# Attention on four column groups with unsplit fp32 probabilities, and its sums by ones from pairs that GpSimd adds

## The chip, the cores and the metric

The kernel runs on eight cores of one Trainium2 chip. Each core computes two of the sixteen batch elements by itself and reads all the weights; the cores exchange nothing. The time is that of the slowest core, in microseconds on the device.

## The reference

One transformer layer with a modulated layer norm, on x of 16 x 512 x 512 with 16 heads of 32. Everything is fp32.

```python
xn = modulate(layernorm(x), shift_a, scale_a)        # shift, scale = t_emb @ wt_attn + bt_attn
q, k, v = (heads(xn @ w + b) for w, b in ((wq, bq), (wk, bk), (wv, bv)))
scores = einsum('bhqd,bhkd->bhqk', q, k) / sqrt(32)
out = einsum('bhqk,bhkd->bhqd', softmax(scores), v)
x = x + (merge(out) @ wo + bo)
xn = modulate(layernorm(x), shift_f, scale_f)
x = x + (gelu(xn @ w1 + b1) @ w2 + b2)               # w1: 512 x 2048, w2: 2048 x 512
```

## The kernel before

Matmuls run on words of type fp32r. To keep the precision of fp32, an operand is split into a rounded part (hi) and a rest (lo), and a product is three matmuls: hi by hi, hi by lo, lo by hi (`PASSES`). The order on each of the engines is written out by hand. A pass over a batch element has 64 slots `tau`; there is an opening pass (-1), then pass 0 and pass 1. A **step** here is two slots of pass 0 or 1, so steps 0 to 31 belong to the first batch element and 32 to 63 to the second.

In each step TensorE does, in this order:

- **ST** (L530): two matmuls that give the scores of one head, transposed (keys on partitions), for two key tiles, into the PSUM pair `st_pair`. They wait until ScalarE has read the pair of the step before (`full_done`). The operand `stack` holds the split q and k of a head and one row with the negative maximum of each query, so that the exponential is safe.
- **AV** (L484, L486, `attend`): values by probabilities, two steps behind. The probabilities are split into `p_hi` and `p_lo`, the values into 32 + 32 columns plus a column of ones (`VW` is 65), whose product is the sum of the probabilities. So there are two matmuls for each head and key tile, four in a step, into one bank `U` of 65 rows.
- **S** (L542): scores of a head four heads ahead, queries on partitions, into `s_pair`, for the maximum.
- Parts of a **unit** (`UNITS`, `project`): one projection of q, k, v or the output for one group of four heads, in three or four parts of three (q, k), six half-long (v) or four (o) matmuls, in the slots that the table lists. Two banks `G` alternate. ScalarE copies hi, VectorE the rest (`evacuate`).
- Turns (`TURNS`): transposes of the rows of maxima (`neg`), of the next element's normed rows (`x`), of the second norm (`f`), and the spread of the reciprocals over heads (`recip`, L513).

ScalarE computes the exponential (L762) of the pair and rounds it (L765). VectorE subtracts to get `p_lo` (L906), and takes the maximum of each S pair (L941). For each head, ScalarE copies U to `u_sb` (`copy_u`, L716), SP sends the sum to `sums` and both halves to `halves` by DMA (`heads_out`). For each group of four heads VectorE takes the reciprocal of 64x32 (L913), GpSimd splits it and adds the halves (L1131), two DMAs bring it to rows, one matmul spreads it, VectorE multiplies (`normalise`) and ScalarE and VectorE split the result into `attnT` (`attention_hi`, `attention_lo`).

SP's queue is in order as well: row of maxima (L1253, two slots after its turn), heads of the stack (`STACK_AT`, three DMAs per head), x of the other element, the weights of the second modulation (`WT_LOAD_AT`, 1 MB for each half), heads out.

After the passes comes the feed-forward part, 32 steps of twelve up and twelve down matmuls, in which the last group of heads and the second element's norm are also finished.

Of the kernel before, what the change touches and what calls it, by code (L numbers as in the profile page):

```python
# [47 lines left out]
def conditioned_layer(nc, x, condT_in, vecs, wq, wk, wv, wo, bo, wt_attn, wt_ffn, w1, w2, b2, out):  # L48
# [10 lines left out]
    VW = 2 * HD + 1  # L59
# [70 lines left out]
    p_hi = at("p_hi", [P, 4, T], p_place)  # L130
    p_lo = at("p_lo", [P, 4, T], p_place + 4 * TILE)
    p_full = at("p_full", [P, 4, T], pf_place)
    u_place = take(2 * TILE)
    u_sb = at("u_sb", [VW, 2, T], u_place)
    rows = at("rows", [P, 2, T], u_place)
    ROW = 96
    halves = at("halves", [P, 2, 2, T], halves_place)
    third_halves = at("third_halves", [P, 2, T], qkv_place + (FRING - 1) * 2 * D * 4)
# [8 lines left out]
    sums = sb("sums", [HG * 16, T // 16])  # L147
    recips = sb("recips", [HG * 16, 3, T // 16])
    head_ones_raw = sb("head_ones_raw", [P, P])
    head_ones = sb("head_ones", [P, P])  # L150
# [6 lines left out]
    v_op = sb("v_op", [P, TT, NH, VW])  # L157


    res = [xz, halves[:].rearrange("p g c t -> p (g c) t")]  # L160
    zrows = staging
    lnT, fnT = [attnT, xnT], [xnT, attnT]
    hid, hid_full = p_hi, p_full

    with ExitStack() as whole:
# [6 lines left out]
        ST, S, G, TR, U = ps[0:2], ps[2:4], ps[4:6], ps[6], ps[7]  # L172
        ACC, HB, TB = ps[0:4], ps[4:6], ps[6:8]
# [19 lines left out]
        v_ready, v_hi, v_lo = sem("v_ready"), sem("v_hi"), sem("v_lo")  # L193
# [5 lines left out]
        st_ready, full_done, exp_done, av_done = sem("st_ready"), sem("full_done"), sem("exp_done"), sem("av_done")  # L199
        split_dve, split_pool = sem("split_dve"), sem("split_pool")  # L200
        u_copied, halves_added, normed = sem("u_copied"), sem("halves_added"), sem("normed")
        halves_landed = [sem(f"halves_landed{i}") for i in range(2)]
        sum_landed = [sem(f"sum_landed{i}") for i in range(2)]
        recip_full, recip_hi, recip_done = sem("recip_full"), sem("recip_hi"), sem("recip_done")
        recip_row_landed, recip_spread = sem("recip_row_landed"), sem("recip_spread")
        head_ones_step = sem("head_ones_step")
# [19 lines left out]
        def whole_slot(t):  # L226
# [6 lines left out]
                 (0, "k", 1, 0, whole_slot(9), 40), (0, "q", 1, 0, whole_slot(10), 44), (0, "v", 1, 0, whole_slot(11), 48),  # L233
                 (0, "k", 1, 1, whole_slot(12), 53), (0, "q", 1, 1, whole_slot(13), 56), (0, "v", 1, 1, [55, 57, 59, 60], 61),
# [4 lines left out]

        TURNS = sorted([(36 if t == 8 else SUB * t + 1, "neg", (t + 2) // NH, (t + 2) % NH // 2) for t in range(0, NH, 2)]
                       + [(23, "x", 1, 0), (27, "x", 1, 1), (30, "x", 1, 2), (34, "x", 1, 3)]
                       + [(50, "f", -1, 0), (51, "f", -1, 1), (53, "f", -1, 2), (54, "f", -1, 3)]
                       + [(32, "recip", 0, 0), (46, "recip", 0, 1), (62, "recip", 0, 2), (14, "recip", -1, 3)])

        ATTN_AT = [{37: (0, 0), 51: (0, 1)}, {3: (-1, 2), 18: (-1, 3), 47: (0, 0), 54: (0, 1)}]
        RECIP_AT = {23: (0, 0), 39: (0, 1), 55: (0, 2), 7: (-1, 3)}


        STACK_LATE = {45: [(1, 0)], 47: [(1, 1)], 48: [(1, 2)], 49: [(1, 3)], 57: [(1, 4)], 58: [(1, 5)], 60: [(1, 6)]}
        STACK_AT = {-1: {45: [(1, 0)], 47: [(1, 1)], 48: [(1, 2)], 49: [(1, 3)],
                         54: [(1, 4)], 56: [(1, 5)], 60: [(1, 6)], 62: [(1, 7)]},
                    0: STACK_LATE | {12: [(0, 8)], 13: [(0, 9)], 14: [(0, 10)], 16: [(0, 11)],
# [37 lines left out]
        MOMENTS_AT, ROWS_AT = 15, {16: 0, 17: 1, 19: 2, 20: 3}  # L292
        RESID_AT = {7: 0, 13: 1, 17: 2, 21: 3}

        MOMENTS2_AT, ROWS2_AT = 44, [47, 47, 48, 48]


        UNMAXED = NH * NB - 4
# [1064 lines left out]
```

## Time and profile before

| | us |
|---|---|
| median of three runs | 461.88 (460.83 to 499.75) |
| profiled execution | 459.88 |
| its span, slowest core | 458.3 |
| spans of the eight cores | 452.7 to 458.3 |
| TensorE, VectorE, ScalarE, GpSimd busy | 427.8, 314.0, 249.2, 80.1 |
| granted clock, both dies | 0.992 and 0.991 |

The span runs from the first to the last instruction; the profiled execution's own time is 1.58 us longer. The busy time of TensorE counts matmuls with modelled ends that overlap the next one's start, so the time that a matmul takes from its engine is read from start to start.

### The profile page before, as it was taken

The numbers are of one execution on the slowest core, as the hardware profiler recorded it, in microseconds if no ns is written. First come the engines' busy times: TensorE is split into PE (matmuls) and PEld (weight loads), VectorE is DVE, ScalarE is ACT, GpSimd is POOL, SyncE is SP. The second block draws the span as 40 slices with busy tenths as digits, with TensorE's granted clock in tenths as the row PEclk, the third lists the DMA queues.
The fourth block names the chain that finished last, engine by engine and source line by source line (L and its number), as shares of the span: only waits on it lengthen the run. The fifth ranks groups of instructions, "written<-read, shape, count | busy, mean of one in ns | idle before, by whom it ended". The sixth has DMA issues, their size and how long they took to land.

```text
span 458.3 us, 7324 instructions; the slowest of 8 cores (452.7 to 458.3 us)
## 1 busy us (share of the span) xinstructions
PE 427.8 (93%) x1988; PEld 325.7 (71%) x1988; DVE 314.0 (69%) x418; ACT 249.2 (54%) x329; POOL 80.1 (17%) x77
## 2 busy tenths in 40 slices
PE   5989499998999989999988889999999999999997
PEld 5768366774677757767754457888888888888885
DVE  2455559989988889888799887764545675554423
ACT  1263168789878888787678864412224533333310
POOL 5047000620010206120021106140130011110000
PEclk9999889999999999999998999999999999999999
DMA  7945962515225353614323225712213452331002
GB/s 188 315 142 139 216 198 58 138 46 129 51 55 129 72 123 107 148 25 113 75 86 101 57 74 159 248 66 93 52 43 94 156 184 96 113 94 47 0 1 92
DMA packets 28534, 49.53 MB, mean 108 GB/s; under 512 B 6608, under 2 KB 6736, under 8 KB 28496
## 3 DMA queue, kind: packets, MB, share of 16 engines
q1 hardware_dynamic: 28496, 49.08, 37.9%
q8 instruction: 18, 0.29, 0.3%
q14 instruction: 20, 0.16, 0.1%
HBM read 29.92 MB, written 2.10 MB: 70 GB/s over the span
## 4 chain that ended last, share of the span: by engine, by line
PE 76%; DVE 7%; issue 6%; ACT 4%; SPq 3%; DMA 3%; POOL 0%; DVEq 0%; ACTq 0%; POOLq 0%
PE ps L502 18%; PE st_pair L625 9%; PE s_pair L625 9%; PE ps L446 7%; PE st_pair L530 5%; PE ps L484 5%; PE ps L399 5%; PE s_pair L542 5%; PE ps L486 5%; PE ps L456 3%; SPq L1262 2%; DVE p_lo L906 2%; DMA stack<-rows 2%; DMA xz<-x_part 1%; DVE neg_max L941 1%
## 5 line engine op out<-in xcount | busy, mean ns | idle before, releaser
L941 DVE TENSOR_REDUCE neg_max<-s_pair 128x2 f32<-128x1024 f32 x60 | 73.3, 1222 | 21.2 <-PE s_pair L542 21.1
L762 ACT ACTIVATE p_full<-st_pair 128x1024 f32<-128x1024 f32 x64 | 65.5, 1024 | 28.7 <-PE st_pair L530 26.7
L906 DVE TENSOR_TENSOR p_lo<-p_full,p_hi 128x1024 fp32r<-128x1024 f32 x64 | 77.7, 1215 | 0.7 <-ACT p_hi L765 0.6
L765 ACT ACTIVATE p_hi<-p_full 128x1024 fp32r<-128x1024 f32 x64 | 68.0, 1062 | 11.2 <-PE ps L486 2.2
L807 ACT ACTIVATE p_full<-ps,vec 128x512 f32<-128x512 f32 x32 | 22.0, 686 | 63.1 <-PE ps L502 63.1
L484 PE MATMUL ps<-p_hi,v_op 128*65 128x512 f32 x120 | 47.6, 397 | 8.0 <-ACT u_sb L716 5.0
L1044 DVE CAST p_hi<-p_full 128x512 fp32r<-128x512 f32 x32 | 14.9, 466 | 57.3 <-PE s_pair L625 54.3
L530 PE MATMUL st_pair<-stack 97*128 97x512 f32 x128 | 43.6, 422 | 7.6 <-DMA stack<-rows 6.6
L502 PE MATMUL ps<-xnT,w_ring 128*128 128x512 f32 x192 | 47.8, 395 | 1.3 <-ACT p_full L807 1.3
L625 PE MATMUL s_pair<-w_ring,p_hi 128*128 128x512 f32 x192 | 48.7, 389 | 0.0
L625 PE MATMUL st_pair<-w_ring,p_hi 128*128 128x512 f32 x192 | 48.7, 389 | 0.0
L486 PE MATMUL ps<-p_lo,v_op 128*65 128x512 f32 x120 | 47.1, 393 | 0.0
L502 PE MATMUL ps<-attnT,w_ring 128*128 128x512 f32 x192 | 46.1, 389 | 0.0
L502 PEld LDWEIGHTS ps<-xnT,w_ring 128*128 128x128 f32 x192 | 35.4, 188 | 9.9 <-issue 2.7
L625 PEld LDWEIGHTS st_pair<-w_ring,p_hi 128*128 128x128 f32 x192 | 36.0, 188 | 7.5
L502 PEld LDWEIGHTS ps<-attnT,w_ring 128*128 128x128 f32 x192 | 36.0, 188 | 7.5
L625 PEld LDWEIGHTS s_pair<-w_ring,p_hi 128*128 128x128 f32 x192 | 36.0, 188 | 7.5
L542 PE MATMUL s_pair<-stack 96*128 96x512 f32 x120 | 38.7, 404 | 0.1
L484 PEld LDWEIGHTS ps<-p_hi,v_op 128*65 128x65 f32 x120 | 16.2, 135 | 23.4 <-issue 15.9
L530 PEld LDWEIGHTS st_pair<-stack 97*128 97x128 f32 x128 | 21.5, 194 | 15.5 <-issue 12.2
L542 PEld LDWEIGHTS s_pair<-stack 96*128 96x128 f32 x120 | 22.0, 191 | 10.3 <-issue 3.8
L1121 POOL CAST recips<-recips 64x32 fp32r<-64x32 f32 x8 | 6.1, 757 | 132.5 <-DVE recips L913 132.5
(156 smaller groups left out, 622.5 us busy)
## 6 DMA issues: line engine op xcount, KB each, us to landing
stack<-staging SPq DMA_DIRECT2D x84, 128.0 KB, 2.4
raw<-w SPq DMA_DIRECT2D x32, 256.0 KB, 2.7
raw_high<-w SPq DMA_DIRECT2D x32, 256.0 KB, 2.9
halves<-u_sb SPq DMA_DIRECT2D x56, 64.0 KB, 2.0
wt_raw_attn<-wt_attn SPq DMA_DIRECT2D x4, 512.0 KB, 10.7
wt_raw_ffn<-wt_ffn SPq DMA_DIRECT2D x4, 512.0 KB, 6.7
xz<-x_part SPq DMA_DIRECT2D x2, 1024.0 KB, 7.2
stack<-staging_second SPq DMA_DIRECT2D x12, 128.0 KB, 7.5
```

What stands on the lines that cost most here:

```text
L399: last = pe.matmul(bank[:], r(attnT[:, a, g, n * P:(n + 1) * P]), r(w_o[:, c, g, :]), start=(m == 0), stop=(m == 11))
L446: last = pe.matmul(bank[:], r(w_at[kind][:, a, part, n * P:(n + 1) * P]), r(lnT[bb][:, c, part, :]), start=(part == 0 and j == 0), stop=(p ...
L484: pe.matmul(u_bank(NH * (b + rel) + h)[0:VW, :], r(v_op[:, kt, h, :]), r(p_hi[:, kt, :]), start=(kt == 0), stop=False)
L486: pe.matmul(u_bank(NH * (b + rel) + h)[0:VW, :], r(v_op[:, kt, h, :]), r(p_lo[:, kt, :]), start=False, stop=(kt == TT - 1)).then_inc(av_do ...
L502: last = pe.matmul(HB[i % 2][:], r(w1_ring[:, i % FRING, a, k, :]), r(fnT[b][:, d, k, :]), start=(k == 0 and j == 0), stop=(k == KD - 1 an ...
L530: pe.matmul(ST[e][:], r(stack[0:97, 1, t % RING, (s + e) * P:(s + e + 1) * P]), r(stack[0:97, 0, t % RING, :]), start=True, stop=True).the ...
L542: pe.matmul(s_banks(b + rel, pair)[0][e][:], r(stack[0:96, 0, h % RING, (s + e) * P:(s + e + 1) * P]), r(stack[0:96, 1, h % RING, :]), sta ...
L625: last = pe.matmul(ACC[q][:], r(hid[:, 2 * (i % 2) + a, q * P:(q + 1) * P]), r(w2_ring[:, i % FRING, d, :]), start=(c == 0 and j == 0), st ...
L762: act.activation(p_full[:, pair, :], st_pair[:], ACT.Exp, scale=SCALE).then_inc(full_done, 1)
L765: act.activation(r(p_hi[:, pair, :]), p_full[:, pair, :], ACT.Copy).then_inc(exp_done, 1)
L906: dve.tensor_tensor(r(p_lo[:, mine, :]), p_full[:, mine, :], p_hi[:, mine, :], ALU.subtract).then_inc(split_dve, 1)
L941: dve.tensor_reduce(neg_max[:, h // 2 % 2, h % 2, s:s + 2], s_banks(bb, (SUB * h + s) // 2)[1][:], AX.X, ALU.max, negate=True).then_inc(ma ...
```

## The change

- The probabilities stay unsplit in fp32. Rounding and `p_lo` go, and with them a ring `probs` of six steps takes the place of `p_hi`, `p_lo` and `p_full`.
- A step of ST now takes one key tile of **two** heads (`pair_step`, `PAIRS`), and pairs of even and odd number alternate, so that two steps in a row hold tiles of the four heads of a group.
- AV is done every second step for two steps at once: four fp32 matmuls of 128x32 by 128x512, each into its own 32 rows of `U` (a quad). The first and the last quad hold two tiles of the same two heads. Values are unsplit, 32 columns.
- GpSimd adds the probabilities of two key tiles (`add_pair`, 128x1024), 32 times. `add_keys` sums them over keys with a block of ones, four fp32 matmuls on four column groups into the bank `SUM`, twice for each group of four heads; so the sum of a head stands on the 32 rows of the head, and VectorE's reciprocal is 128x512 (`reciprocals`). The DMAs of heads, sums and reciprocals, the split of the reciprocals and the spreading matmul go; `copy_u` copies two heads (64x512) at a time.
- `SUM` takes one of the two projection banks: after the seven units of the opening all units use the one bank `G` (`unit_bank`, `bank_freed`).
- The tables of slots are written anew: units (one v unit moves from pass 0 to pass 1), turns, stack, and the first half of the modulation's weights, which SP loads at slot 63 of the opening instead of 50. Rows of maxima are turned one to two slots earlier in most places.

```diff
-        ST, S, G, TR, U = ps[0:2], ps[2:4], ps[4:6], ps[6], ps[7]
+        ST, S, G, SUM, TR, U = ps[0:2], ps[2:4], ps[4], ps[5], ps[6], ps[7]
...
+                 (0, "k", 0, 2, [0, 1, 2, 3], 4), (0, "q", 0, 2, [5, 6, 7, 8], 9), (0, "v", 0, 3, [10, 11, 12, 13], 14),
+                 (0, "k", 0, 3, [17, 18, 19, 20], 22), (0, "q", 0, 3, [24, 24, 25, 26], 27),
+                 (0, "k", 1, 0, [34, 35, 36, 37], 39), (0, "q", 1, 0, [40, 40, 41, 42], 43), (0, "v", 1, 0, [44, 45, 46, 47], 48),
+                 (0, "k", 1, 1, [49, 50, 51, 52], 56), (0, "q", 1, 1, [57, 58, 58, 59], 60),
+                 (1, "v", 1, 1, [0, 1, 2, 3], 4), (1, "k", 1, 2, [5, 5, 6, 6], 8), (1, "q", 1, 2, [9, 9, 10, 10], 11),
+                 (1, "v", 1, 2, [12, 13, 14, 14], 15), (1, "o", 0, 0, [16, 16, 17], 18),
+                 (1, "k", 1, 3, [20, 20, 21, 21], 23), (1, "q", 1, 3, [24, 24, 25, 26], 27), (1, "o", 0, 1, [28, 29, 30], 31),
+                 (1, "v", 1, 3, [32, 33, 33, 34], 35), (1, "o", 0, 2, [36, 36, 37], 38), (1, "o", 0, 3, [40, 40, 41], 42)]
+        OPENING_UNITS = 7
...
+        def pair_step(hp, kt):
+            j = SUB * (hp // 2) + kt
+            if hp % 2 == 0:
+                return j if j < 2 else 2 * j - 2
+            return 2 * j + 3 if j < 30 else 62 + j - 30
+        PAIRS = sorted([(hp, kt) for hp in range(NH) for kt in range(TT)], key=lambda pair: pair_step(*pair))
...
+        ADD_AT = {2 * pair_step(hp, 2 * part + 1) + 1: (hp, part) for hp, part in ADDS}
+        SUMS_AT = {16 * g + 16 + 8 * part: (g, part) for g in range(2 * NG) for part in range(2)}
+        COPY_AT = {16 * (hp // 2) + (24 if hp % 2 else 16): hp for hp in range(NH)}
+        RECIP_AT = {16 * g + 25: g for g in range(2 * NG)}
+        NORM_AT = {16 * g + 27: g for g in range(2 * NG)}
...
-        WT_LOAD_AT = {(-1, 50): 1, (0, 5): 0}
+        WT_LOAD_AT = {(-1, 63): 1, (0, 5): 0}
...
+                def attend(quad):
+                    for hp, kt in PAIRS[2 * quad:2 * quad + 2]:
+                        bb, g = hp // 8, hp % 8 // 2
+                        wait(pe, full_done, pair_step(hp, kt) + 1)
+                        if kt == 0:
+                            wait(pe, u_copied, hp - 1)
...
+                    for hp, kt in PAIRS[2 * quad:2 * quad + 2]:
+                        for e in range(2):
+                            q, m = 2 * (hp % 2) + e, pair_step(hp, kt)
+                            last = pe.matmul(U[HD * q:HD * (q + 1), :], v_op[:, kt, (2 * hp + e) % NH, :],
+                                             probs[:, 2 * (m % PRING) + e, :], start=(kt == 0), stop=(kt == TT - 1))
+                    last.then_inc(av_done, 1)
+
+                def add_keys(g, part):
+                    for hp in (2 * g, 2 * g + 1):
+                        wait(pe, pair_added, add_count(hp, part))
+                    if part == 0:
+                        wait(pe, recip_done, g)
...
+                    for y in range(2):
+                        for e in range(2):
+                            q = 2 * y + e
+                            last = pe.matmul(SUM[HD * q:HD * (q + 1), :], ones_quad[:],
+                                             (y_sums[:, e, :] if y else x_sums[:, part, e, :]),
+                                             start=(part == 0), stop=(part == 1))
+                    last.then_inc(sums_done, 1)
...
+                            for e in range(2):
+                                h = (2 * hp + e) % RING
+                                pe.matmul(ST[e][:], r(stack[0:97, 1, h, kt * P:(kt + 1) * P]),
+                                          r(stack[0:97, 0, h, :]), start=True, stop=True).then_inc(st_ready, 1)
+                            if m % 2 == 1 and m >= 3:
+                                attend((m - 3) // 2)
+                            if 2 * m in SUMS_AT:
+                                add_keys(*SUMS_AT[2 * m])
...
                             wait(act, st_ready, 2 * m + 2)
-                            pair_split(act, m - 2)
-                            act.activation(p_full[:, pair, :], st_pair[:], ACT.Exp, scale=SCALE).then_inc(full_done, 1)
-                            wait(act, full_done, m + 1)
-                            wait(act, av_done, 2 * m - 2)
-                            act.activation(r(p_hi[:, pair, :]), p_full[:, pair, :], ACT.Copy).then_inc(exp_done, 1)
+                            if m >= PRING:
+                                hp, kt = PAIRS[m - PRING]
+                                wait(act, av_done, (m - PRING) // 2 + 1)
+                                wait(act, pair_added, add_count(hp, kt // 2))
+                            act.activation(probs[:, mine, :], st_pair[:], ACT.Exp, scale=SCALE).then_inc(full_done, 1)
...
+                def reciprocals(group):
+                    wait(dve, sums_done, 2 * group + 2)
+                    wait(dve, normed, group)
+                    dve.reciprocal(recip[:], SUM[:]).then_inc(recip_done, 1)
...
+                def add_pair(hp, part):
+                    g, y = hp // 2, hp % 2
+                    first, second = pair_step(hp, 2 * part), pair_step(hp, 2 * part + 1)
+                    wait(pool, full_done, second + 1)
+                    wait(pool, sums_done, 2 * g - 1 + part if not y else 2 * g + part)
+                    pool.tensor_tensor(y_sums[:] if y else x_sums[:, part],
+                                       probs[:, 2 * (first % PRING):2 * (first % PRING) + 2, :],
+                                       probs[:, 2 * (second % PRING):2 * (second % PRING) + 2, :],
+                                       ALU.add).then_inc(pair_added, 1)
```

## Rows read from the trace of the kernel before

**Rows 1.** Page: granted clock by slice (tenths); shares of the chain that ended last.

```profile
PEclk9999889999999999999998999999999999999999
...
PE 76%; DVE 7%; issue 6%; ACT 4%; SPq 3%; DMA 3%; POOL 0%; DVEq 0%; ACTq 0%; POOLq 0%
```

**Rows 2.** Stages: length, each engine's busy us (xinstructions), clock, DMA, GB/s.

```profile
0.00:57.00 57.00, 42.73 (x270) 35.81 (x270) 27.59 (x48) 18.24 (x24) 20.96 (x20) 0.97 0.73 200
57.00:162.30 105.30, 101.03 (x468) 70.22 (x468) 90.44 (x103) 85.58 (x105) 14.34 (x16) 0.98 0.39 98
162.30:233.80 71.50, 69.65 (x320) 50.91 (x320) 61.53 (x65) 55.23 (x67) 13.76 (x13) 1.00 0.37 92
233.80:275.50 41.70, 34.86 (x138) 20.94 (x137) 37.78 (x54) 33.10 (x41) 4.71 (x7) 0.96 0.29 87
275.50:458.30 182.80, 179.55 (x798) 147.86 (x796) 96.71 (x150) 57.08 (x94) 26.30 (x22) 1.00 0.30 96
```

**Rows 3.** Timeline of TensorE, one dense step: start us, us, engine, line, operation.

```profile
88.71 0.71 PE L530 MATMUL st_pair<-stack 97*128 97x512 f32 x2
89.25 0.40 PE L484 MATMUL ps<-p_hi,v_op 128*65 128x512 f32 x1
...
90.17 0.62 PE L542 MATMUL s_pair<-stack 96*128 96x512 f32 x2
90.62 1.55 PE L446 MATMUL ps<-attnT,w_k 128*128 128x512 f32 x6
92.02 0.40 PE L530 MATMUL st_pair<-stack 97*128 97x512 f32 x1
```

**Rows 4.** The same view, fp32 matmuls of the opening.

```profile
16.51 1.95 PE L509 MATMUL ps<-ident 128*128 128x128 f32 x16
18.39 1.07 PE L421 MATMUL ps<-wt_raw_attn,cond_quad 128*32 128x512 f32 x8
19.39 1.38 PE L509 MATMUL ps<-ident 128*128 128x128 f32 x10
```

**Rows 5.** Groups by line: xcount, busy us, mean ns, idle before, releasers.

```profile
L906 DVE TENSOR_TENSOR p_lo<-p_full,p_hi 128x1024 fp32r<-128x1024 f32 x64 | 77.7, 1215 | 0.7 <-ACT p_hi L765 0.6
L941 DVE TENSOR_REDUCE neg_max<-s_pair 128x2 f32<-128x1024 f32 x60 | 73.3, 1222 | 21.2 <-PE s_pair L542 21.1
...
L762 ACT ACTIVATE p_full<-st_pair 128x1024 f32<-128x1024 f32 x64 | 65.5, 1024 | 28.7 <-PE st_pair L530 26.7 <-DVE p_lo L906 1.3
...
L716 ACT ACTIVATE u_sb<-ps 65x512 f32<-65x512 f32 x30 | 17.3, 576 | 3.3 <-PE ps L486 3.3
...
L889 DVE SCALAR_TENSOR_TENSOR staging<-ps,vec,staging 128x512 fp32r<-128x512 f32 x14 | 10.5, 748 | 7.0 <-ACT staging L703 6.9
...
L703 ACT ACTIVATE staging<-ps,vec 128x512 fp32r<-128x512 f32 x14 | 9.5, 678 | 2.6 <-PE ps L446 2.2 <-DMA stack<-staging 0.2
...
L1099 POOL TENSOR_TENSOR xz<-xz,bo_b 128x512 f32<-128x512 f32 x4 | 7.2, 1824 | 21.4 <-DMA xz<-x_part 21.4
...
L1116 POOL TENSOR_TENSOR w_v<-w_raw_v,w_v 128x1024 fp32r<-128x1024 f32 x2 | 4.8, 2403 | 15.4 <-DVE w_q L845 15.4
...
L913 DVE RECIPROCAL recips<-sums 64x32 f32<-64x32 f32 x8 | 2.7, 338 | 0.0
```

**Rows 6.** Timeline of all engines, end of the opening and first ST.

```profile
45.42 0.63 PE L542 MATMUL st_pair<-stack 96*128 96x512 f32 x2
...
46.16 1.23 DVE L941 TENSOR_REDUCE neg_max<-st_pair 128x2 f32<-128x1024 f32 x1 [0.68 <-PE st_pair L542]
...
48.86 0.77 SPq L1253 DMA_DIRECT2D stack<-rows  x1
...
49.74 3.85 SPq L1262 DMA_DIRECT2D stack<-staging_second  x6
...
57.00 1.19 PE L530 MATMUL st_pair<-stack 97*128 97x512 f32 x2 [6.58 <-DMA stack<-rows]
```

**Rows 7.** The same view, first turn of the second norm.

```profile
248.18 1.49 PE L572 MATMUL ps<-ident,staging 128*128 128x128 f32 x8 [0.58 <-DVE staging L994]
```

More of the change, by code:

```diff
@@ L311, in s_banks, with add_count, unit_bank @@
             return (ST, st_pair) if first and pair % 2 == 0 else (S, s_pair)
-        def u_bank(head):
-            return S[0] if head >= UNMAXED and head % 2 == 0 else U
-        def splits_on_pool(n):
-            return n % SUB in POOL_KT[n // 64]
-        def pair_split(eng, m):
-            wait(eng, split_dve, m + 1)
-            wait(eng, split_pool, sum(splits_on_pool(n) for n in range(2 * m + 2)))
+        def add_count(hp, part):
+            return ADDS.index((hp, part)) + 1
+        def unit_bank(i):
+            return SUM if i < OPENING_UNITS and i % 2 else G
         def unit_index(kind, b, n):
@@ L435, in project @@
                     _, kind, bb, n, _, _ = UNITS[i]
-                    bank = G[i % 2]
+                    bank = unit_bank(i)
                     if part == 0:
@@ new lines, in add_keys @@
+                def add_keys(g, part):
[3 more added lines that the diff above has]
+                        wait(pe, recip_done, g)
+                    if g == 0 and part == 0:
+                        wait(pe, v_copied, 2)
+                    for y in range(2):
[5 more added lines that the diff above has]
+                    last.then_inc(sums_done, 1)
@@ L509, in stay_warm @@
                         pe.matmul(bank[:, 0:P], ident[:], ident[:], start=True, stop=True)
-                def spread_recips(bb, g):
-                    wait(pe, recip_row_landed, 2 * DMA * (NG * bb + g + 1))
-                    pe.matmul(TR[:], r(head_ones[ROW:ROW + 2 * HG, :]), r(rows[ROW:ROW + 2 * HG, 1, :]),
-                              start=True, stop=True).then_inc(recip_spread, 1)
                 def one_pass(b, live):
@@ L581, in one_pass @@
                             turn_condition(1, T_TURN_AT[tau])
-                        if b == NB - 1 and tau in UP_AT:
-                            up(*UP_AT[tau])
+                        for when in (tau, tau + 0.5):
+                            if b == NB - 1 and when in UP_AT:
+                                up(*UP_AT[when])
                 pe.wait_ge(ident_done, 1)
@@ L909, in reciprocals @@
-                def reciprocals(bb, g):
-                    for i in range(2):
-                        wait(dve, sum_landed[i], DMA * (8 * bb + 2 * g + 2))
-                    wait(dve, recip_done, NG * bb + g)
-                    dve.reciprocal(recips[:, 0, :], sums[:]).then_inc(recip_full, 1)
-                def normalise(bb, g):
-                    wait(dve, recip_spread, NG * bb + g + 1)
-                    wait(dve, halves_added, NG * bb + g + 1)
-                    a = halves_for(bb, g)[:, 0, :]
-                    dve.tensor_tensor(a, TR[:], a, ALU.mult).then_inc(normed, 1)
@@ new lines, in normalise, with attention_lo @@
+                def normalise(group):
+                    wait(dve, u_copied, 2 * group + 2)
+                    wait(dve, recip_done, group + 1)
+                    heads = heads_raw[:, group % 2, :]
+                    dve.tensor_tensor(heads, heads, recip[:], ALU.mult).then_inc(normed, 1)
+                def attention_lo(group):
+                    g = group % NG
+                    wait(dve, attn_hi, group + 1)
+                    dve.scalar_tensor_tensor(r(attnT[:, LO, g, :]), heads_raw[:, g % 2, :],
@@ L1213, in load_weight @@
                     sp.dma_start(w_raw[n][:, h], W_IN[n][h]).then_inc(w_landed[n, h], DMA)
-                def recip_rows(bb, g):
-                    wait(sp, recip_done, NG * bb + g + 1)
-                    wait(sp, recip_spread, NG * bb + g)
-                    for part in range(2):
-                        sp.dma_start(rows[ROW + HG * part:ROW + HG * (part + 1), 1, :],
-                                     recips[:, 1 + part, :]).then_inc(recip_row_landed, DMA)
                 def load_fw(j):
```

326 lines of the change are left out of this document (103 added, 223 removed), and 15 rows, old and new, of tables (STACK_AT, UNITS).

## The prediction

> **What bounds the kernel now.** I read the chain that ended last first [rows 1]: TensorE has 76% of it, so the question is what TensorE does and what it waits for. The stage table [rows 2] comes next. Its first stage is the opening, up to the first ST (the score matmuls that feed the exponential). The second and third are the attention steps 0 to 31 and 32 to 52, the fourth runs from step 53 to the first down matmul, and the fifth is the feed-forward part. In the fifth, 182.8 us, TensorE is full and the change touches nothing but its first steps. The 275.5 us ahead of it are where the change acts.
>
> The TensorE timeline of a dense step [rows 3] gives the slots, from start to start, since the printed durations overlap: two ST 0.54, four AV matmuls 0.92 (0.23 each), two S 0.45, six projection matmuls 1.40 (so 0.70 for a "part" of three), the whole step 3.31. All of them are matmuls of 512 columns, so I count 0.23 for each, and 0.93 for the two ST and two S of a step. In such a step TensorE is the bound. In a step without projections VectorE is: subtracting p_lo (1.22) and the maximum (1.22) [rows 5], with the evacuations between them. The table shows it by VectorE's 90.4 us of 105.3 in the second stage.
>
> **The change part by part.** *AV and sums on TensorE.* 256 matmuls of 0.23 go, 58.9 us. Instead there are 32 quads: four fp32 matmuls, 128x32 by 128x512, each on its own column group. The trace has this very form in the condition matmuls: from 18.39 the eight records (two for each matmul) end in a slot of 1.00 when the next instruction starts at 19.39 [rows 4]. The other end is four one after another: the row ahead of it shows eight fp32 matmuls of 128 columns in 1.88 us, 0.235 each, so 0.94 for 512 columns and 3.76 for four. I take 1.00, since form, type and groups are the same. Quads 0 and 31 hold two tiles for the same two groups and cost 2.0. The sums by ones are 16 more such sets, 16 us. Together 50, 9 us of TensorE less; most of the gain in slots is eaten by the sums.
>
> A rule that speaks against this stands in the Trainium skill, "TensorE: Matmul & The Clock Gate", section "Part 3: Packing small matmuls": four tiles packed by rows were measured at 3.07 times the speed of one after another. By that a quad would be 3.76 / 3.07 = 1.22 us and the 48 sets 10 us dearer, 461; the row of 1.00 here disagrees.
>
> *VectorE and ScalarE.* 64 subtractions of p_lo (1.22 each, 78 us) go, and on ScalarE the rounding of p_hi, one per step. A step without projections then has two loops: S, maximum, S; and ST, exponential, ST. The opening shows the first without p_lo in its way: the maximum starts 0.74 after its S (45.42 and 46.16) and takes 1.23 [rows 6]; with 0.1 back to TensorE, 2.07. The second is 0.47 + 0.3 + 1.02 [rows 5] + 0.1 = 1.9. TensorE's own work in a pair of such steps is 2 x 0.93 + 1.0, plus 1.0 every second pair. So a pair needs 4.1 where two maxima, two subtractions and what lies between them took 5 to 6.
>
> *The reciprocal* becomes 128x512 where it was 64x32 in 338 ns [rows 5]. Ends: 512/32 of that, 5.4 us; or, if 0.16 us of it is fixed (my estimate), 3.1. I take 4.2, between them, as no row says which. VectorE does it behind one maximum and ahead of the next, and the one S pair waits for that. With dense steps of 3 to 4 us around it, about 0.9 us comes through, in three of the six groups of the second and third stage: 2.8 us. At 5.4 it is 2 us in all seven ahead of the feed-forward part.
>
> *GpSimd.* 32 adds of 128x1024. The nearest row, of that size, is 2.40; the slowest add beside a busy VectorE 1.82 for half of it, so 3.65 at most [rows 5]. One is due every two steps (5 to 6 us), the exponential that reuses a slot comes four steps after the second tile, the sums two and a half. I cost it at nothing: the cover is these steps. Between steps 7 and 10, four rows and the moments of the next norm sit in the same queue (about 8 us), and still the sums of step 12 come later. Without that cover each add would show 2.4.
>
> *One bank for projections* (two before). Now the next unit's first matmul waits until ScalarE (0.68) and VectorE (0.75) have emptied the bank [rows 5], and ScalarE does so behind the step's exponential: free 1.9 + 0.68 + 0.75 and a little, 3.4 us after the step's ST, 4.0 with a head copy (0.58) ahead, 2.5 for v, which VectorE no longer touches. I walked through the written slots. In 15 of 21 places TensorE gets there later anyway. In six it stands: 1.2 (v to k in step 24), 2.1 (step 28), 1.6 (step 34), 2.1 (step 36), 1.2 (step 42), and in step 2 under a wait for a DMA that is longer. Sum 8.2.
>
> *Row of maxima.* In the slots 23, 39 and 55 the turn follows its last maximum by one slot; TensorE waits 1.23 + 0.1 for it in steps 11, 19, 27, 43 and 51. *Stack.* Heads 4 and 5 of the second batch are copied after q's last half, in slot 61; from there VectorE's 3.4 us into the step, three issues (half of the 3.85 for six [rows 6]) and a landing, which I put at 2, make some 7 us, and S of step 32 stands 1.8.
>
> *The opening.* TensorE waits 6.58 us before 57.00 for the row of maxima [rows 6]. It was issued at 48.86, behind 1 MB of wt_ffn and two heads of the stack. The 1 MB goes behind the stack now, the row is turned two slots earlier, so the first ST starts when its maxima allow, at 50.7. But the same megabyte, and that of x behind it, are now ahead of the second row, which step 3 needs. Two megabytes at 200 GB/s [rows 2] are 10.5 us from some 52, so step 3, due at 58.2 by TensorE's work, stands until about 62.6: 4.4 of the 6.3 us are given back. If the order in the queue lets the row past, nothing is.
>
> *The sum by stages.* First: 50.7 (57.0 before). Second: TensorE's work is 32 x 0.93 + 16 (quads) + 6 (sums) + 28 (ten units of 2.8) + 6 (condition, turns) = 85.8; with 6.9 for loops and rows of maxima, 4.4 for the DMA, 3.3 for the bank and 1.9 for reciprocals, 102.3 (105.3). Third: in the same order 19.5 + 10 + 6 + 30.8 (eleven units, one more than before) + 0.7 = 67.0, plus 3.3 for loops and rows of maxima, 4.9 for the bank, 1.8 for the stack and 0.9 for a reciprocal, 77.9 (71.5): this stage loses. Fourth: from step 53 to the second norm's first turn, 248.18 [rows 7], it was 14.4, with two p_lo in VectorE's way; 12.3 now. From there on TensorE has six ST 2.8, three quads and one sum 4.0, four turns 2.0, 24 up matmuls 5.6, the last quad 2.0, two sums 2.0 and the third up 2.8, 21.2 in all, against 27.3: 33.4 (41.7). Fifth: 182.8 as before; the last reciprocal has a step of 5.4 us around it. Sum 447.1; the profiled execution is 1.6 above its span (459.88 to 458.3), 448.7; the median of the runs is 2.0 above that execution. Forecast: 451.
>
> **The rivals.** *The bank's handovers take over* (slower). If ScalarE's turn comes later than I walked, in the 15 places that I left at nothing, each shows its 0.68 + 0.75 = 1.43: 21.5 us, 472. It speaks for it that both engines are in order with an exponential or a maximum ahead; against it, that they lose over 1 us per step. From 1.43 per place on it decides. Chance 0.07.
>
> *The reciprocal at its long end, with the DMA as costed*: 7 x 2 us in place of 2.8, 462 at most, some 459 where the next wait hides part. Chance 0.13.
>
> *The clock.* TensorE's row of tenths shows full clock but for two places [rows 1]: after the idle 6.58 us, and near 250 us where the steps were at their thinnest. At half clock a slot doubles. The fourth stage is thinner now up to step 57 (0.93 to 1.9 of work in 1.9); if it and the wait in step 3 bring 8 us more of TensorE work to 1.2 GHz, 459. Chance 0.12.
>
> *Fewer waits than walked.* The reciprocal at 3.1 (2.8 less), the row past the megabytes (4.4), half of the bank's 8.2 (4.1): 440. Chance 0.16.
>
> *Packing falls short*, the change doesn't do what it says: anywhere from 1.00 to 3.76 for a set. At 1.2 the 48 sets cost 10 us more, 461; at 3.76 it is 580. Against it stands the row of the same form. Chance 0.03, two thirds of it near 461.
>
> **How the numbers follow.** The forecast keeps 0.49 with its own spread, 445 to 457. A measurement of this kernel can tell about 2% from no change, 9.2 us, so 452.6 and 471.1 are the lines. Some two thirds of the forecast lie under the first (0.33), with the 0.16 of the fewer waits and 0.03 of reciprocal and clock where they cost little: faster 0.52. The rest of the forecast (0.16), of reciprocal and clock (0.22) and packing near 461 (0.02): within 2%, 0.40. Handovers and serial packing: slower 0.08. The range that leaves out 2 in 10 is 439 to 462.
>
> **What would show it.** The quads: a slot of 1.00 from the first record of an AV set to the next instruction; if it is longer, the sum is wrong by 48 times that. The reciprocal's mean, and the maximum behind it. Waits of projections on the bank: VectorE's lo or ScalarE's v copy as releaser, some 8 us in all. In the opening, ST without a wait for the row, then the condition or ST of step 3 waiting for a DMA. The third stage must be longer than before and the fourth shorter by about 8 us. Wrong would be a forecast that forgets a queue: GpSimd's adds as releaser of the exponential or the sums, or stack copies that land late because they now have fewer steps.

## The result and the profile after

| | before | after |
|---|---|---|
| median of four runs, us | 461.36 (459.75 to 499.75) | 499.61 (496.67 to 501.11) |
| ratio after to before, undisturbed runs | | 1.0834, 95% interval 1.076 to 1.0908 |
| profiled execution, its span | 459.88, 458.3 | 498.62, 497.1 |

The change makes the kernel 8% slower; I had forecast 451. The 499.75 in the first column is a single run 8% above the other three; runs that stand apart like that are left out of the ratios and of the medians below. The page, as in [rows 1]:

```profile
PEclk9999999888799599898899888999999999999999
...
PE 69%; DVE 15%; issue 9%; DMA 3%; ACT 2%; DVEq 0%; SPq 0%; POOL 0%; ACTq 0%; POOLq 0%
```

TensorE's clock is below 0.9 in eleven slices, all of them among the 22 or so of the attention part; [rows 1] had three such slices, in two places. And VectorE has twice its share of the chain. The stages, with the columns and marks of [rows 2]:

```profile
0.00:51.80 51.80, 43.13 (x270) 35.76 (x270) 27.14 (x45) 17.87 (x23) 20.07 (x17) 1.00 0.70 192
51.80:179.40 127.60, 106.52 (x488) 55.49 (x489) 70.95 (x72) 49.70 (x65) 40.19 (x22) 0.89 0.29 72
179.40:268.60 89.20, 76.92 (x388) 46.35 (x388) 43.06 (x41) 30.85 (x41) 31.61 (x15) 0.94 0.31 77
268.60:312.20 43.60, 34.90 (x171) 16.45 (x169) 37.75 (x38) 23.86 (x32) 18.23 (x10) 0.88 0.19 57
312.20:497.10 184.90, 179.78 (x800) 147.63 (x796) 99.89 (x153) 53.51 (x88) 22.91 (x19) 1.00 0.28 90
```

VectorE is busy for less time than before in the second and third stage (114 us against 152), yet they take 40 us longer. I split each stage into TensorE's stands over 0.15 us, the work lost at half clock (half of the time at a granted clock of 0.5 outside these stands), and the rest, which is work at full clock with the shortest stands in it:

| stage | length before, after | stands | lost at half clock | rest |
|---|---|---|---|---|
| first | 57.0, 51.8 | 14.3, 8.5 | 0, 0 | 42.7, 43.3 |
| second | 105.3, 127.6 | 4.0, 21.1 | 2.0, 12.3 | 99.3, 94.2 |
| third | 71.5, 89.2 | 1.8, 12.3 | 0, 5.1 | 69.7, 71.9 |
| fourth | 41.7, 43.6 | 6.6, 8.6 | 1.7, 4.0 | 33.4, 31.0 |
| fifth | 182.8, 184.9 | 0, 1.8 | 0, 0 | 182.8, 183.1 |

So some 4 us of work less are paid for with 26 us more of stands and 18 us more lost to the clock. The largest stands of the attention part (engine, waiting line and what it waited for: sum, times, longest):

```profile
PE ps L562 <- DVE neg_max L924: 8.5, 6, 1.6
PE s_pair L548 <- DVE neg_max L924: 7.6, 7, 2.6
PE ps L441 <- DVE staging L888: 4.3, 2, 2.2
PE ps L575 <- DVE staging L975: 3.8, 1, 3.8
PE st_pair L534 <- ACT probs L767: 3.3, 6, 0.9
PE ps L451 <- DVE staging L888: 2.5, 3, 1.1
...
PE ps L441 <- ACT v_op L709: 2.1, 2, 1.4
```

L562 is the turn of a row of maxima, L548 is S, L441 and L451 are projections on the single bank. How a stand and the clock hang together is seen in TensorE's timeline around one such turn:

```profile
91.04 1.07 PE L477 MATMUL ps<-probs,v_op 128*32 128x512 f32 x8
92.04 0.73 PE L548 MATMUL s_pair<-stack 96*128 96x512 f32 x2
94.36 0.27 PE L562 MATMUL ps<-ident,neg_max 128*8 128x128 f32 x1 [1.58 <-DVE neg_max L924]
94.48 1.00 PE L534 MATMUL st_pair<-stack 97*128 97x512 f32 x2
95.41 1.07 PE L492 MATMUL ps<-x_sums,ones_quad 128*32 128x512 f32 x2
...
97.28 1.11 PE L548 MATMUL s_pair<-stack 96*128 96x512 f32 x2
```

and in the windows of the same stretch (the column ahead of the last two is the granted clock):

```profile
92.04:94.70 2.66, 1.08 (x8) 0.63 (x5) 1.82 (x2) 0.99 (x2) 0.00 (x0) 1.00 0.21 51
94.70:98.10 3.40, 3.40 (x12) 0.98 (x12) 0.12 (x1) 1.88 (x3) 0.57 (x1) 0.50 0.01 1
98.10:101.00 2.90, 2.90 (x16) 2.36 (x15) 2.44 (x2) 0.59 (x1) 1.81 (x1) 1.00 0.01 3
```

The quad at 91.04 ends in a slot of 1.00. Behind the S that follows it TensorE stands 1.58 us, and from 94.70 to 98.10 its clock is 1.2 GHz: the set of ones at 95.41 takes 1.87. The slowest core has 47.8 us of such time, 10.2 before; the two cores with the least (27.3 each) have the shortest spans, 487.5 and 484.1.

The groups that answer to [rows 5]:

```profile
L924 DVE TENSOR_REDUCE neg_max<-s_pair 128x2 f32<-128x1024 f32 x60 | 73.2, 1221 | 99.9 <-PE s_pair L548 97.4
L767 ACT ACTIVATE probs<-st_pair 128x1024 f32<-128x1024 f32 x64 | 65.4, 1023 | 96.7 <-PE st_pair L534 96.6
L1091 POOL TENSOR_TENSOR x_sums<-probs 128x1024 f32<-128x1024 f32 x16 | 38.5, 2409 | 129.0 <-ACT probs L767 102.0
...
L896 DVE RECIPROCAL recip<-ps 128x512 f32<-128x512 f32 x8 | 26.8, 3349 | 0.0
```

The opening, as in [rows 6]: the first ST, the condition matmuls that wait for the moved megabyte, the ST of step 3.

```profile
51.76 0.70 PE L534 MATMUL st_pair<-stack 97*128 97x512 f32 x2 [0.39 <-DVE neg_max L924]
...
61.76 1.05 PE L416 MATMUL ps<-wt_raw_ffn,cond_quad 128*32 128x512 f32 x4 [2.32 <-DMA wt_raw_ffn<-wt_ffn]
...
64.57 0.70 PE L534 MATMUL st_pair<-stack 97*128 97x512 f32 x2 [0.87 <-DMA stack<-rows]
```

And the first turn of the second norm, as in [rows 7], with VectorE's four normed rows ahead of it and the adds beside them:

```profile
278.35 2.37 POOL L1091 TENSOR_TENSOR x_sums<-probs 128x1024 f32<-128x1024 f32 x1 [0.27 <-POOL rstd L1060]
278.47 5.93 DVE L975 TENSOR_SCALAR staging<-xz,neg_mean,rstd 128x512 f32<-128x512 f32 x4
...
280.68 2.53 POOL L1091 TENSOR_TENSOR y_sums<-probs 128x1024 f32<-128x1024 f32 x1
...
284.66 1.94 PE L575 MATMUL ps<-ident,staging 128*128 128x128 f32 x8 [3.78 <-DVE staging L975]
```

### The profile page after: what moved, and what is told of

Same layout as the page of the kernel before. It is cut to its first block, busy times and chain, and to the rows that moved or that the text cites. A ratio compares the mean times of both kernels' runs of the same rounds, so it can differ in the third digit from the quotient of the medians.

```text
span 497.1 us, 6974 instructions; the slowest of 8 cores (484.1 to 497.1 us)
## 1 busy us (share of the span) xinstructions
PE 441.3 (89%) x2108; PEld 301.7 (61%) x2108; DVE 278.8 (56%) x346; ACT 175.8 (35%) x248; POOL 133.0 (27%) x82
## 4 chain that ended last, share of the span: by engine, by line
PE 69%; DVE 15%; issue 9%; DMA 3%; ACT 2%; DVEq 0%; SPq 0%; POOL 0%; ACTq 0%; POOLq 0%
PE ps L509 15%; PE st_pair L628 8%; PE s_pair L628 8%; PE ps L441 7%; PE s_pair L548 6%; PE ps L477 5%; PE ps L451 5%; PE st_pair L534 4%; PE ps L394 4%; DVE neg_max L924 3%; DVE recip L896 3%; PE ps L492 3%; DMA stack<-rows 2%; DMA xz<-x_part 1%; DVE staging L888 1%
## 5 line engine op out<-in xcount | busy, mean ns | idle before, releaser
L767 ACT ACTIVATE probs<-st_pair 128x1024 f32<-128x1024 f32 x64 | 65.4, 1023 | 96.7 <-PE st_pair L534 96.6
L1091 POOL TENSOR_TENSOR x_sums<-probs 128x1024 f32<-128x1024 f32 x16 | 38.5, 2409 | 129.0 <-ACT probs L767 102.0
L548 PE MATMUL s_pair<-stack 96*128 96x512 f32 x120 | 45.2, 460 | 9.0 <-DVE neg_max L924 7.6
L548 PEld LDWEIGHTS s_pair<-stack 96*128 96x128 f32 x120 | 19.7, 200 | 51.0 <-issue 50.2
L1091 POOL TENSOR_TENSOR y_sums<-probs 128x1024 f32<-128x1024 f32 x16 | 38.6, 2413 | 38.8 <-ACT probs L767 28.5
L628 PE MATMUL st_pair<-w_ring,hid 128*128 128x512 f32 x192 | 49.0, 390 | 0.0
L628 PE MATMUL s_pair<-w_ring,hid 128*128 128x512 f32 x192 | 48.8, 389 | 0.0
L628 PEld LDWEIGHTS st_pair<-w_ring,hid 128*128 128x128 f32 x192 | 35.9, 188 | 8.5 <-issue 1.2
L628 PEld LDWEIGHTS s_pair<-w_ring,hid 128*128 128x128 f32 x192 | 36.0, 188 | 7.5
L477 PE MATMUL ps<-probs,v_op 128*32 128x512 f32 x256 | 39.6, 666 | 0.5 <-ACT probs L767 0.5
L896 DVE RECIPROCAL recip<-ps 128x512 f32<-128x512 f32 x8 | 26.8, 3349 | 0.0
L1026 DVE TENSOR_TENSOR hid<-hid_full,hid 128x512 fp32r<-128x512 f32 x32 | 24.6, 769 | 3.3
L394 PE MATMUL ps<-w_o,attnT 128*128 128x512 f32 x96 | 24.9, 410 | 1.1 <-DVE staging L888 1.1
```

Of the source, the lines that this page charges most:

```text
L394: last = pe.matmul(bank[:], r(attnT[:, a, g, n * P:(n + 1) * P]), r(w_o[:, c, g, :]), start=(m == 0), stop=(m == 11))
L477: last = pe.matmul(U[HD * q:HD * (q + 1), :], v_op[:, kt, (2 * hp + e) % NH, :], probs[:, 2 * (m % PRING) + e, :], start=(kt == 0), stop=( ...
L548: pe.matmul(s_banks(b + rel, pair)[0][e][:], r(stack[0:96, 0, h % RING, (s + e) * P:(s + e + 1) * P]), r(stack[0:96, 1, h % RING, :]), sta ...
L628: last = pe.matmul(ACC[q][:], r(hid[:, 2 * (i % 2) + a, q * P:(q + 1) * P]), r(w2_ring[:, i % FRING, d, :]), start=(c == 0 and j == 0), st ...
L767: act.activation(probs[:, mine, :], st_pair[:], ACT.Exp, scale=SCALE).then_inc(full_done, 1)
L896: dve.reciprocal(recip[:], SUM[:]).then_inc(recip_done, 1)
```

## The experiments

My theory after the result: the stands pull the clock down behind them, and GpSimd's adds lengthen VectorE's work and with it the stands. The rivals: the stands cost only their own length; the loss is the sums' own work; the loss is the single bank. All times below are medians against 499.61, and "half clock" is the slowest core's time at 1.2 GHz. A difference of two such times is good to some 3 us: the four runs after the change lie between 496.67 and 501.11, and taken by the ratios to the kernel before, the differences shift by up to 2 us.

**Filling the stands.** Identity matmuls into TR ahead of the turns of maxima in slots 23, 39 and 55, behind the bank's handovers and ahead of the second norm's turns.

```diff
+        FILL_AT = {(0, 49): 3, (0, 57): 8, (1, 5): 5, (1, 9): 8, (1, 20): 4, (1, 28): 4}
...
+                                if b >= 0 and when in (23, 39, 55):
+                                    stay_warm(6, TR)
```

> The changed kernel with small matmuls of the identity (128 columns, 0.235 us each, results read by nobody) put on TensorE just ahead of twelve of its waits: six ahead of each row of maxima that is turned one slot after its last maximum, three to eight ahead of six units that wait for the single projection bank, twelve ahead of the second norm's first turn. Nothing else moves. Clock theory (TensorE's stands of 1 to 2 us drop it to 1.2 GHz for the stretch behind them, and that costs about half of the 47 us that the changed kernel spends there): half-clock time falls below 15 us and the time by 12 to 18 us, to 482 to 488. Rival (the waits themselves and VectorE's lateness make the loss, the low clock only fills stands): within 4 us of 499.6, though the clock rises.

492.48, ratio 1.0637 (1.0545 to 1.073). The gain of 7 us is less than the 12 to 18 that I expected, the half clock did not fall below 15 us on the slowest core, and the cores differ:

```profile
core 0: 480.8 us, clock 0.989
...
core 3: 491.3 us, clock 0.975
```

Core 0 has 10.2 us at half clock, core 3 24.6. Without a wait taken away, matmuls that compute nothing make the kernel faster: the clock is part of the loss.

**Adds on VectorE** in place of GpSimd, in the same order.

```diff
-                    pool.tensor_tensor(y_sums[:] if y else x_sums[:, part],
+                    dve.tensor_tensor(y_sums[:] if y else x_sums[:, part],
                                        probs[:, 2 * (first % PRING):2 * (first % PRING) + 2, :],
```

> The 32 adds of probabilities (128x1024) are issued by VectorE, behind the maximum of the same step, instead of GpSimd. Port theory (while a GpSimd add of 2.4 us runs, VectorE's casts and two-input operations from SBUF stand, so maxima, row turns and the x chain come late): casts of 128x512 back from 1.07 to 0.42 us, subtracts from 1.19 to 0.69, the second norm's rows from 1.54 to 0.55, and the time falls by 8 to 15 us, to 485 to 492, although VectorE takes over 32 x 1.2 = 39 us. Rival (VectorE's share is what paces the steps): the 39 us delay the maxima, 505 or more.

501.82, ratio 1.0896 (1.0858 to 1.0933): as after, and neither the 485 to 492 nor the 505 that I had expected. The add takes VectorE 1.29 us, 41 us in all. The casts of xt did come back, to 0.42 us, while VectorE has 41 us more to do. So moving the adds gains nothing, and this run can't tell a lengthened VectorE from a loss that has nothing to do with the adds. The next ones do.

**No sums, with one bank and with two.** Adds, ones sets, reciprocals and the division are left out; in the second kernel the bank `SUM` serves the projections again.

```diff
-                            if 2 * m in SUMS_AT:
-                                add_keys(*SUMS_AT[2 * m])
...
-            return SUM if i < OPENING_UNITS and i % 2 else G
+            return SUM if i % 2 else G
```

> Leaves out the sums: no adds on GpSimd, no matmuls by ones, no reciprocals and no multiplication by them (the heads go on undivided). One projection bank as in the changed kernel. Port theory with reciprocals: VectorE 35 us less and no GpSimd adds, TensorE 16 us less: 465 to 475. Clock theory: TensorE is thinner by 16 us while its stands for bank and row of maxima stay, so half-clock time stays at 40 us or more, and less than 20 us comes back: 480 to 488.

> As the kernel without sums, but the bank that they leave free is the second projection bank again, in turn for every unit. Bank theory: the stands of TensorE for VectorE's lo and ScalarE's copy of v (about 10 us in the changed kernel) go, with the low clock behind them: 12 to 20 us less than the kernel without sums with one bank. If the other waits take their place: under 5 us less.

473.94, ratio 1.0292 (1.025 to 1.0334), and 458.3, ratio 0.9945 (0.9914 to 0.9976). The first lies in the range of the port theory; the clock theory was right in the half clock, 41 us, and wrong in the time. The sums cost 25.7 us, the single bank 15.6 in a kernel without them (11.2 us of stands on it there). Even with both gone, and with no division at all, the kernel is only level with the one before: 9.7 us of stands at the turns and 30.7 us at half clock are left.

**The sums in parts**: no adds (the sets sum a constant), no ones sets (two of 16 stay, to define the divisor), no reciprocals (one of eight stays).

```diff
-                        if 64 * b + tau in ADD_AT:
-                            add_pair(*ADD_AT[64 * b + tau])
+                        if (b, tau) == (0, 0):
+                            wait(pool, w_lo_done, len(W_PIECES) - W_FIRST)
+                            pool.memset(x_sums[:], 1.0).then_inc(pair_added, 1)
+                            pool.memset(y_sums[:], 1.0).then_inc(pair_added, 1)
```

```diff
+                    if (g, part) in ((0, 0), (0, 1)):
```

```diff
+                    if group == 0:
+                        dve.reciprocal(recip[:], SUM[:]).then_inc(recip_done, 1)
```

> Leaves out GpSimd's 32 adds (the sums by ones are taken from a constant block instead, so the probabilities are not what is summed); the 16 ones sets, the reciprocals and the single bank stay. If the adds cost nothing, as I predicted, the time stays at 497 to 501. If they cost by stretching VectorE's copies and subtractions beside them (a cast of 0.42 us took 2.27 beside an add), the staging of q and k comes sooner and the single bank is free sooner: 486 to 492, and VectorE's mean cast is back at some 0.45 us.

> Leaves out 14 of the 16 ones sets on TensorE (all groups are divided by the first group's sums); adds, reciprocals and the single bank stay. If each set costs its slot of 1.00 us, as I predicted, 14 us less: 484 to 487. If TensorE stands anyway in those steps, waiting for the maxima and the bank, most of it turns into waits: 490 to 496. If the stands behind it push more stretches to half clock, no gain at all: 497 to 501.

> Leaves out seven of the eight reciprocals (3.35 us each on VectorE; all groups are multiplied with the first group's); adds, ones sets and the single bank stay. By my prediction the seven let 2.8 us through (3 groups x 0.9): 496 to 498. If most of each 3.35 us delays the next maximum and with it S and the turn, some 2 to 2.5 us per group, 14 to 18 us with the half clock behind it: 481 to 486.

482.01 (1.0482, 1.042 to 1.0543), 494.75 (1.0735, 1.0683 to 1.0787) and 496.28 (1.0791, 1.073 to 1.0852). The adds, which I had costed at nothing, cost 17.6 us, more than I expected even by the theory of the lengthened VectorE (486 to 492). Fourteen ones sets give back 4.9: their work goes (the rest falls by 15.6), but the stands grow by 4.3 and the time at half clock from 47.8 to 61.8. Seven reciprocals give 3.3, which is not clear of noise, since its runs (495.67 to 499.49) overlap with those after; the 14 to 18 us are out. The three parts add up to 25.8, against 25.7 for the sums as a whole. What the adds do to VectorE is seen where both run. After:

```profile
116.80 1.22 DVE L924 TENSOR_REDUCE neg_max<-s_pair 128x2 f32<-128x1024 f32 x1 [1.30 <-PE s_pair L548]
117.94 2.27 DVE L860 CAST xnT<-xt 128x512 fp32r<-128x512 f32 x1
120.31 2.68 DVE L862 TENSOR_TENSOR xnT<-xt,xnT 128x512 fp32r<-128x512 f32 x1
```

GpSimd in the same stretch:

```profile
117.53 2.38 POOL L1091 TENSOR_TENSOR x_sums<-probs 128x1024 f32<-128x1024 f32 x1 [12.36 <-ACT probs L767]
119.89 2.55 POOL L1091 TENSOR_TENSOR y_sums<-probs 128x1024 f32<-128x1024 f32 x1
```

The same two instructions without adds:

```profile
113.55 0.42 DVE L857 CAST xnT<-xt 128x512 fp32r<-128x512 f32 x1
114.07 0.69 DVE L859 TENSOR_TENSOR xnT<-xt,xnT 128x512 fp32r<-128x512 f32 x1
```

The cast ends at 120.21 and the subtraction at 122.99, a little after the two adds. VectorE's groups between 52 and 300 us, after:

```profile
L888 DVE SCALAR_TENSOR_TENSOR staging<-ps,vec,staging 128x512 fp32r<-128x512 f32 x12 | 8.9, 745 | 1.1 <-ACT staging L702 1.0
L975 DVE TENSOR_SCALAR staging<-xz,neg_mean,rstd 128x512 f32<-128x512 f32 x4 | 5.9, 1542 | 0.1
L902 DVE TENSOR_TENSOR heads_raw<-heads_raw,recip 128x512 f32<-128x512 f32 x6 | 5.6, 934 | 0.0
...
L931 DVE BATCH_NORM_STATS2 stats<-xz 128x6 f32<-128x512 f32 x4 | 2.7, 684 | 0.0
```

and without adds:

```profile
L885 DVE SCALAR_TENSOR_TENSOR staging<-ps,vec,staging 128x512 fp32r<-128x512 f32 x12 | 9.0, 746 | 1.4 <-ACT staging L702 1.3
...
L899 DVE TENSOR_TENSOR heads_raw<-heads_raw,recip 128x512 f32<-128x512 f32 x7 | 4.8, 681 | 0.0
L972 DVE TENSOR_SCALAR staging<-xz,neg_mean,rstd 128x512 f32<-128x512 f32 x4 | 3.8, 1020 | 0.1
...
L928 DVE BATCH_NORM_STATS2 stats<-xz 128x6 f32<-128x512 f32 x4 | 2.7, 683 | 0.0
```

Casts, normed rows and two-input operations with all operands in SBUF are longer beside an add that began ahead of them; the one subtraction that began first, at 292.60, took 0.69 us, and the add beside it 2.92 where 2.4 is usual. Those that read PSUM (L888, the maximum) are not, and neither are the statistics of L931, with one operand in SBUF, two of whose four ran wholly beside an add. On the slowest cores the stands fall from 52.3 to 43.0 and the time at half clock from 47.8 to 24.6, which is 9.3 us of stands and 9.1 of lost work; so on these cores about half of what the adds cost comes by way of the clock.

**Adds that nobody waits for**: as without adds, but GpSimd adds a constant block to itself at the old places.

```diff
+                    pool.tensor_tensor(unused[:], y_sums[:], y_sums[:], ALU.add).then_inc(unused_added, 1)
```

> As the run without adds (sums of a constant), but GpSimd does 32 adds of the same size at the same places on a constant block, and nobody waits for their results. If the 17.6 us come from what the adds do to VectorE's instructions beside them, they come back: 495 to 500. If they come from the waits for the adds (the slots of the probabilities, the sums), the time stays at 481 to 484.

493.6, ratio 1.0734 (1.0693 to 1.0775), just under the 495 to 500 of the first theory: 11.6 of the 17.6 us come back with no wait on them.

```profile
L1089 POOL TENSOR_TENSOR unused<-y_sums 128x1024 f32<-128x1024 f32 x32 | 61.5, 1922 | 168.8 <-ACT probs L767 168.0
```

These adds, with one block as both operands, are shorter (1.92 us against 2.41), so 0.8 of the dose gives 0.66 of the effect. Most of the cost is the adds' presence; whether the last 2 to 3 us, which are within the noise, are waits for them stays open (no stand on an add shows in the trace after).

**Turns one slot later.** The turns of slots 23 and 39 move behind the S of the next step.

```diff
-        TURNS = sorted([({2: 8}.get(t, SUB * t + (1 if t % 4 == 0 else -1)), "neg", ...
+        TURNS = sorted([({2: 8, 6: 24, 10: 40}.get(t, SUB * t + (1 if t % 4 == 0 else -1)), "neg", ...
```

> The whole computation; the turns of the rows of maxima in slots 23 and 39 move one slot later, behind the S of the next step, which waits for the same maximum anyway. Four of the six waits of about 1.6 us go. If a wait costs its own length and the stretch at half clock behind it (about 2 us of work lost each), 486 to 491. If it costs its own length only, 493 to 494. If S waits for the maximum in its place, or the first ST of the group for the row's DMA, nothing: 497 to 501.

488.43, ratio 1.0612 (1.0558 to 1.0666). Four stands of 1.58 us, 6.3 in all, were worth 11.2. On the slowest cores all stands together fall by 7.1 us and the lost work by 4.1, so the part above their own length is mostly the clock. The stretch shown above is now

```profile
94.35 0.70 PE L534 MATMUL st_pair<-stack 97*128 97x512 f32 x2 [0.22 <-ACT probs L767]
94.98 1.06 PE L477 MATMUL ps<-probs,v_op 128*32 128x512 f32 x8
95.98 0.74 PE L548 MATMUL s_pair<-stack 96*128 96x512 f32 x2
96.55 0.63 PE L534 MATMUL st_pair<-stack 97*128 97x512 f32 x2
97.11 0.62 PE L492 MATMUL ps<-x_sums,ones_quad 128*32 128x512 f32 x2
```

with no stand above 0.22 us, and its clock is 1.00.

**Terms together**: no adds and later turns; no sums, two banks and later turns; and, for the whole computation, later turns with the fill at the other places.

> Leaves out the adds (sums of a constant) and moves the turns of slots 23 and 39; one bank, ones sets and reciprocals stay. If the two terms are separate, 499.6 less 17.6 less 11.2: 469 to 473. If the adds cost mostly by lengthening those same waits, 476 to 480.

> Leaves out the sums, the adds, the reciprocals and the division, has two projection banks, and the turns of slots 23 and 39 one slot later. Against 458.4 without the turns: if a wait costs its own 1.6 us and the half clock behind it, as the turns alone gave 11 us in the changed kernel, 447 to 450. If only its own length, 452. If the maxima set the pace with two banks, 456 to 459.

> The whole computation: later turns of slots 23 and 39, and identity matmuls that keep TensorE at work ahead of the other waits (slot 55, three places behind the single bank, the turns of the second norm). If the half clock is what is left to win, 480 to 485 and granted clock above 0.98. If the fill only takes the place of the stand and of work, 487 to 491.

472.37 (1.0235, 1.0194 to 1.0275): adds and turns give 27.2 together, 28.8 one by one, so they are separate terms. 455.53 (0.9842, 0.9776 to 0.9907): only 2.8 with two banks, which is within the noise; seven cores have spans of 444.2 to 449.6, the eighth 454.1, so the expected 447 to 450 was missed at the slowest core. 484.4 (1.0496, 1.0449 to 1.0543), the time that the clock theory expected, with a granted clock of 0.979 to 0.993 on the cores; it is the fastest version of the change as a whole, and still 5% slower than before.

**The late megabyte in the kernel before**, the one line of the change that [rows 6] spoke for.

```diff
-        WT_LOAD_AT = {(-1, 50): 1, (0, 5): 0}
+        WT_LOAD_AT = {(-1, 63): 1, (0, 5): 0}
```

> The kernel before with one line of the change, the whole computation: the first half of the modulation's weights is loaded at slot 63 of the opening. By my prediction the first ST starts at about 51 (57.00 before) and 4.4 us are given back behind it, where the condition matmuls and the row of step 3 wait for the megabytes: 458 to 460 against 461. If the queue gives nothing back: 454 to 456. If all is given back: 461 to 462.

458.14, ratio 0.9943 (0.9904 to 0.9982): 0.6% less than the kernel before, the size of the gain of the last kernel without sums and below the 2% that I call faster. The time lies in the range that I expected, but not for my reason. The first ST stands no longer for the row:

```profile
51.42 0.70 PE L530 MATMUL st_pair<-stack 97*128 97x512 f32 x2 [0.40 <-DVE neg_max L941]
```

No TensorE instruction waits for the megabyte here. So it is not the megabytes that keep the gain at 3 us, against the 5.6 by which the first ST is earlier. What the trace shows in their place is this: S stands 1.60 us at 53.73 in its turn, and its two matmuls then take 1.19 where 0.62 is usual. And the wait for the row differed by core: in the kernel before, the first ST began at 51.2 (core 0) to 57.0 (core 1, the slowest), here at 49.5 to 51.6, so only a late core had 5.6 us to win.

## Why the prediction was wrong

*The quads* were right: 1.00 us a slot, so the rival of packing that falls short is out, and the 1.22 us that I had worked out from the Trainium skill's factor ("TensorE: Matmul & The Clock Gate", "Part 3: Packing small matmuls") is not what these sets take.

*"GpSimd ... I cost it at nothing"* is the step that failed first. I asked only who waits for the adds, and no stand in the trace after ends on one; so the sign that I had named, GpSimd as a releaser, did not show either. I did not ask what the adds do to VectorE beside them: 17.6 us in all, of which 11.6 show with the waits gone. The Trainium skill, "SBUF — State Buffer", section "Who interferes with whom", says that a VectorE copy or cast in a two-port mode, or an instruction with two SBUF inputs, shares a port with GpSimd and that one blocks the other, while instructions with one SBUF input in other modes do not contend. The trace agrees (0.42 to 2.27 us for the cast, 0.684 and 0.683 for the statistics, 0.745 and 0.746 for the evacuation from PSUM).

*A wait at its own length* failed next, in the maxima, the bank and the second norm alike. I found most places and sizes of the stands: the turns of maxima at 1.33 were 1.58, the bank's 8.2 us were 9.9. But behind most stands of this size what follows runs at half clock: four turns of 6.3 us were worth 11.2, and the bank, with 11.2 us of stands in a kernel without sums, 15.6. *The clock* stood among the rivals, with 8 us of work that double, so 8 us lost, drawn from two places only; 18 us more were lost (38 us more at half clock); the ten stretches are spread over three stages. The ones sets show the other side of it: they cost 16 us of slots, and without them most of that comes back as stands and lost clock.

*The work itself* was counted too low, a mis-sized term: 85.8 and 67.0 us in the second and third stage, where the rest in the table is 94.2 and 71.9. These 13 us do not show as short stands: those below 0.15 us add up to 0.01 us there, by the modelled ends of the matmuls. At full clock, from start to start and without the stands, a matmul of ST or S took 0.29 to 0.30 us where I counted 0.23 for each, which is some 7 and 5 us. I had read the 0.93 from one dense step [rows 3]; in the second stage of the kernel before, the same matmuls took 0.27 (ST) and 0.25 (S) in the mean. By itself this term would have carried the forecast of 451 to 464, past the end of the range.

*The reciprocal* lay between its ends (3.35 us, between 3.1 and 5.4, below the 4.2 that I took); its cost, 3.3 us for seven against the 2.8 forecast, agrees but is not clear of noise, and the rival's 14 us are out. *The handovers*: the rival had all 15 further places show their 1.43; eight stands show in all, four of them in steps that I had named (24, 28, 34, 36), so it did not decide. *The opening*: first ST at 51.76 (50.7), step 3 at 64.57 (62.6). The mechanism held, the megabyte being late for the condition matmuls first. *The third stage* became longer, as forecast, but by 17.7 us and not 6.4. *The fourth* did not become shorter: 43.6 against the forecast 33.4. Without the adds it takes 36.9 (its window, with the columns of [rows 2]):

```profile
258.60:295.50 36.90, 32.45 (x170) 15.78 (x168) 33.35 (x43) 23.87 (x32) 7.45 (x7) 0.95 0.23 71
```

So 6.7 of the 10.2 us come with the adds. The largest stand there is that of the second norm's turn: VectorE's four normed rows take 5.93 us beside the adds and 3.8 without them, and the turn waits 3.78 and 1.73.

Set against the forecast span of 447.1, the 50.0 us are 1.1 in the first stage, 25.3 in the second (clock 12.3, work 8.4, stands 4.6), 11.3 in the third (clock 5.1, work 4.9, stands 1.4), 10.2 in the fourth and 2.1 in the fifth, which takes 182.6 without the adds. The range was too narrow because I let each wait vary by itself and left out what they share, the adds beside VectorE and the clock behind a stand, and because it gave the slots of ST and S no room at all.

## What to carry to other kernels

Where TensorE is close to being the bound, price a stand above its own length if the granted clock falls behind it (1.8 times for the four of 1.58 us here), and look for the slot in which the next instruction waits for the same thing anyway. Work that is moved to GpSimd is not free because GpSimd is idle: look at which casts and two-input operations of VectorE beside it have all operands in SBUF. Work taken off TensorE is worth its slot only if the waits of that step don't grow by as much.

## What the runs showed of the hardware

Behind a stand of 1.58 us TensorE's granted clock was 0.50 for 3.4 us; of the ten such stretches of the slowest core (3.4 to 10.2 us) nine begin in or behind a stand of 1.58 to 3.78 us, and one where two of 0.77 and 1.07 lie close together. Not every stand has one: behind those of 2.32 at 61.76 and of 1.58 at 263.49 the clock stayed full. A cast of 128x512 that takes 0.42 us took 2.27 and a subtraction of 0.69 took 2.68 beside two adds in a row; statistics of 128x512 took 0.684 beside one add or none. Four fp32 matmuls on four column groups took 1.00 us at full clock, 1.87 at half. A reciprocal of 128x512 took 3.35 us, that of 64x32 338 ns [rows 5].
